# Inner-norm powers on GpSimd: one operation of 24 columns against four of 6 in successive slots

**Profile.** One profiled execution on the slowest core, in us unless ns is written; L12 is line 12 of the kernel. 1 busy time (PEld: TensorE's weight loads), 2 busy tenths in 40 slices (PEclk: granted clock), 3 DMA queues, 4 the chain that ended last, 5 costly groups with the idle time before them and its releaser, 6 DMA issues.

```text
span 1786.7 us, 33706 instructions
## 1 busy us (share of the span) xinstructions
PE 1510.0 (85%) x12653; PEld 869.4 (49%) x12717; DVE 1349.2 (76%) x2739; ACT 956.5 (54%) x2049; POOL 728.1 (41%) x848
## 2 busy tenths in 40 slices
PE   1978994799998989898989898989898989898862
PEld 1447782445554545454545454545454545454431
DVE  1347664887889898989888888888888888887433
ACT  0233331156666666666666565656566656565740
POOL 1013324323545453545454545444444444433432
PEclk9989885899999999999999999999999999999995
DMA  6800003432223233333323332223232323230000
GB/s 125 153 0 1 1 1 39 50 46 39 30 32 41 39 40 42 37 42 38 41 38 41 39 41 33 41 33 41 32 41 33 41 32 41 33 41 2 6 5 4
DMA packets 68036, 64.95 MB, mean 36 GB/s; under 512 B 31361, under 2 KB 67138, under 8 KB 67202
## 3 DMA queue, kind: packets, MB, share of 16 engines
q1 hardware_dynamic: 59548, 60.70, 25.2%
q10 hardware_dynamic: 8326, 2.10, 0.6%
HBM read 12.38 MB, written 2.90 MB: 9 GB/s over the span
## 4 chain that ended last, share of the span: by engine, by line
PE 48%; DVE 30%; ACT 8%; issue 6%; POOL 6%; SPq 2%; DMA 1%; POOLq 0%; ACTq 0%; DVEq 0%
PE PS L1378 11%; DVE NM L978 10%; PE PS L1340 8%; PE PS L1355 7%; PE PS L1390 4%; POOL S L567 4%; ACT PT L680 3%; PE PS L1258 2%; PE PS L1408 2%; DVE NP L978 2%; PE PS L1226 2%; DVE OT L1007 2%; PE PS L1485 2%; PE PS L1358 2%; DVE Y L1125 1%
## 5 line engine op out<-in xcount | busy, mean ns | idle before, releaser
L680 ACT ACTIVATE PT<-PS 128x392 f32<-128x392 f32 (+3 forms) x1408 | 690.2, 522 | 286.1 <-PE PS L1340 274.7
L978 DVE TENSOR_REDUCE NM<-PS 128x1 f32<-128x452 f32 (+4 forms) x1216 | 690.2, 587 | 163.3 <-PE PS L1355 105.5
L1355 PE MATMUL PS<-KA,QA 125*128 125x452 bf16 (+5 forms) x2048 | 490.9, 292 | 64.4 <-DVE NM L978 28.2
L1340 PE MATMUL PS<-QA,KA 128*128 128x392 bf16 (+3 forms) x1344 | 460.4, 345 | 65.8 <-ACT PT L680 59.0
L505 POOL TENSOR_SCALAR_AFFINE_SELECT PT<-PT 128x512 f32<-128x512 f32 (+1 forms) x384 | 249.1, 658 | 373.9 <-ACT PT L680 372.4
L1378 PE MATMUL PS<-PT,VA 128*32 128x196 f32 (+4 forms) x5120 | 305.9, 366 | 0.4 <-POOL PT L505 0.4
L1355 PEld LDWEIGHTS PS<-KA,QA 125*128 125x128 bf16 (+1 forms) x2048 | 181.5, 100 | 204.4 <-DVE NM L978 93.4
L1340 PEld LDWEIGHTS PS<-QA,KA 128*128 128x128 bf16 (+1 forms) x1408 | 143.7, 103 | 251.1 <-ACT PT L680 162.7
L1358 PE MATMUL PS<-MASKB,IDB 128*128 128x128 bf16 (+3 forms) x896 | 226.7, 253 | 0.0
L1378 PEld LDWEIGHTS PS<-PT,VA 128*32 128x32 f32 x5120 | 138.0, 109 | 151.2 <-issue 124.1
L567 POOL TENSOR_TENSOR S<-S,HALF 128x24 f32<-128x24 f32 x32 | 137.0, 4282 | 2.7
(11 more groups left out here) (223 smaller groups left out, 1879.0 us busy)
## 6 DMA issues: line engine op xcount, KB each, us to landing
QA<-Q SPq DMA_DIRECT2D x192, 177.0 KB, 6.4
X<-in_x SPq DMA_DIRECT2D x48, 196.0 KB
KA<-K SPq DMA_DIRECT2D x128, 44.2 KB, 6.8
KA<-K2B SPq DMA_DIRECT2D x64, 44.2 KB, 7.0
MT<-MK SPq DMA_DIRECT2D x64, 44.2 KB, 4.6
out<-OUT SPq DMA_DIRECT2D x16, 160.0 KB
H<-in_txt ACTq DMA_DIRECT2D x6, 256.0 KB
QA<-NT SPq DMA_DIRECT2D x32, 33.2 KB
```

The lines of the kernel that those rows point to most:

```text
L680: act.activation(PT[j][0:r, e0:e0 + ne, lo - j * P:lo - j * P + w], PS[0:r, ring_bank(S_BANKS, p, slot), 0:ne * w].rearrange("p (e w) -> p ...
L978: dve.tensor_reduce(dst, PS[0:r, ring_bank(M_BANKS, 1 - p, slot), 0:ne * w].rearrange("p (e w) -> p e w", e=ne), AX.X, ALU.max, negate=Tru ...
L1340: pe.matmul(PS[0:r, ring_bank(S_BANKS, p, slot), 0:ne * w], KA[p][:, n, j * P:j * P + r], QA[p][:, h0:h0 + ne, lo:lo + w], start=True, sto ...
L1355: mm = pe.matmul(bank[:, e * w:(e + 1) * w], QA[q][0:P - MROWS, n * EXPERTS + e0 + e, s0:s0 + r], KA[q][0:P - MROWS, n, lo:lo + w], start= ...
```

**Old kernel.**

| | before |
|---|---|
| median of 3 runs | 1797.12 us |
| lowest to highest | 1790.67 to 1797.96 us |
| the profiled execution | 1788.46 us |
| its span in the profile | 1786.7 us |
| mean granted TensorE clock | 0.954 |
| busy PE, DVE, ACT, POOL | 85%, 76%, 54%, 41% |
| chain that ended last: PE, DVE, ACT, POOL | 48%, 30%, 8%, 6% |
| GpSimd's 24-column powers (L567), 32 of them | 137.0 us busy, 4282 ns mean |

**Reference program.**

```python
    def layernorm(x, g, b):
        m = jnp.mean(x, axis=-1, keepdims=True)
        v = jnp.mean((x - m) ** 2, axis=-1, keepdims=True)
        return (x - m) / jnp.sqrt(v + EPS) * g + b
    ...
    scores = jnp.einsum('bnesd,bntd->bnest', q, k) * d ** 0.5 + causal
    att = jax.nn.softmax(scores, axis=-1)
    qkv = jnp.einsum('bnest,bntd->bnesd', att, v)
    ...
    mixed = jnp.einsum('bnsed,bnse->bnsd', out.reshape(b, nh, s, ne, d), gs)
    resid = sx[jnp.arange(nh), jnp.arange(nh)]
    hn = layernorm(mixed + resid, ln_g, ln_b)
    f_n = jnp.transpose(hn, (0, 2, 1, 3)).reshape(b, s, h)
    fx = f_n.reshape(b, s, nh, d)
    ...
    hx = jnp.where(pm, 0.0, hx @ fc2_w.T + fc2_b)
    hx = layernorm(hx + fx, fnorm_g, fnorm_b)
```

**Modification.** GpSimd's power of the 24 columns (4 heads x 6 tiles) becomes four powers of the 6 columns of one head each. The first stays in slot `at + 4` behind the epsilon, the others stand in slots `at + 5` to `at + 7`, within a slot after the query split and before the mask. Each raises the semaphore by one, and VectorE's multiply in slot `at + 8` waits for all four.

```diff
--- before.py
+++ after.py
@@ -564,7 +564,11 @@
                                 pool.tensor_scalar(S1[:, v, :], S1[:, v - 1, :], 1.0 / D, INNER_EPS, ALU.mult, ALU.add
                                                    ).then_inc(S(f"{name}_eps"), 1)
                                 pool.wait_ge(S(f"{name}_eps"), b + 1)
-                                pool.tensor_tensor(S1[:, v + 1, :], S1[:, v, :], NEG_HALF, ALU.pow).then_inc(S(f"{name}_rstd"), 1)
+                            for n in range(HEADS):
+                                if slot == at + n:
+                                    k6 = slice(n * TILES, (n + 1) * TILES)
+                                    pool.tensor_tensor(S1[:, v + 1, k6], S1[:, v, k6], NEG_HALF[:, 0:TILES], ALU.pow
+                                                       ).then_inc(S(f"{name}_rstd"), 1)
                         if slot == SLOTS - 1:
 
                             done(pool, "fgate", b + 1)
@@ -1024,7 +1028,7 @@
                         dve.wait_ge(S(f"{name}_squared"), b + 1)
                         stage(dve.reduce_sum(S1[:, v - 1, :], GL[:, :, :, :].rearrange("p k e g -> p k (e g)"), AX.X), f"{name}_var")
                     if slot == at + NORM_LAG:
-                        dve.wait_ge(S(f"{name}_rstd"), b + 1)
+                        dve.wait_ge(S(f"{name}_rstd"), HEADS * (b + 1))
                         stage(dve.tensor_tensor(YC[:, :, :], YC[:, :, :], s1(v + 1), ALU.mult), f"{name}_norm")
                     if slot == at + NORM_LAG + 1:
                         done(dve, f"{name}_norm", b + 1)
```

**Effect.** Slower: a run takes 4.1% more time than it did.

The changed kernel takes 1869.36 us (median of 4, 1863.38 to 1872.29) against 1795.73 us for the kernel before (median of 4): 73.6 us more, a ratio of 1.041 with a 95% interval of 1.0375 to 1.0444. The profiled execution took 1869.24 us, with a span of 1867.5 us and a mean granted TensorE clock of 0.936 (0.954 before).

What follows compares the result with a forecast made beforehand. Bound by a TensorE, VectorE and ScalarE loop with one GpSimd handover; 37 us (first norm, nearly all) plus half to nearly all of 53 us (second) gives about 70 us on 1797: 1866 us, range 1822 to 1893.

Steps and rivals of the forecast that it cites:

- That the power had no slack: In both inner norms, GpSimd's 24-column power ends with almost no slack before VectorE's multiply; multiply starts 922.52 and 953.73 us.
- That the pieces cost more than one power: On GpSimd, four 6-column powers take about 5.6 us with gaps, against 4.18 us for one: 1.4 us more.
- That work between the pieces delays the last one: GpSimd's in-order mask (first norm) and query remainder (second) make the last piece about 2.3 and 3.3 us later.
- That half to nearly all of the second delay reaches the end: Second norm: of 16 x 3.3 = 53 us, half to nearly all counts, as three banks of maxima keep TensorE running awhile.
- That TensorE's clock stays full: In the stretch where the change acts, TensorE's granted clock is full and is expected to stay so.
- The strongest way to the other side: VectorE catches up between its maxima, earlier masks and remainders shorten other waits; time stays about 1795 us; within 0.5% 0.07.

**Why the prediction of about 70 us more was right, and where its steps missed.**

The main cause: VectorE's multiply in each inner norm waits for GpSimd's power, with next to no slack, and it now waits for the last of four pieces, which ends 1.63 us later in the first norm and 2.54 us in the second. VectorE stands still for it (76.2 us in 32 waits, 15.4 us in 5 before), and TensorE waits for VectorE's banks. In the last three of the 16 batches the delays are smaller, so the two handovers grew by 61 us in all, of the 73.6 us measured. The rest is mostly TensorE's clock, which falls behind these waits, about 15 us as an estimate, and a multiply that now runs beside a mask, less what VectorE catches up.

**That the power had no slack.** The prediction read this from the starts: the multiply began as the power ended in the first norm, and within 0.1 us of it in the second. It held: with the four pieces in the first norm alone the multiply came 1.63 us later and the kernel took 26.9 us more, and with them in the second alone 2.54 us and 53.8 us. That the first is so near 16 x 1.63 = 26 us, "nearly all" as predicted, is partly luck. At the full clock VectorE caught up 0.47 us behind that multiply (25.16 us in place of 25.63 us to the next norm's sum), and behind 6 of the first 13 such waits the clock fell and cost 1.0 to 1.2 us, which cancelled it.

**That the pieces cost more than one power.** The prediction took 5.6 us for four against 4.18 us, 1.4 us more. Measured are 1.31 us a piece without gaps, 5.24 us, so about 1.1 us more. (In the second norm the one power took 4.45 us and the four pieces 5.51 us, also 1.1 us more.) With all four pieces in one slot, both norms together lost 2.18 us a batch and the kernel 41.5 us. (The pieces have a quarter of the columns and take 1.31 of 4.17 us, so part of a power's time does not depend on its columns.)

**That work between the pieces delays the last one.** It held in kind, and was sized too high. The prediction put a mask of 0.9 us in the first norm and a query split of 2.0 us in the second; they took 0.60 us and 0.50 + 0.86 us with 0.1 us between. The durations of before had been read at other moments, against other work of VectorE (the split at 0.86 + 1.15 us), and did not carry over to the new place. So the direct delays were 1.63 and 2.54 us and not 2.3 and 3.3 us: 67 us and not 90 us for 16 such batches, and 61 us with the last three as they were. (By the prediction's own terms, 1.4 and 2.0 us, the second would have been 3.4 us.)

**That half to nearly all of the second delay reaches the end.** All of it did, and more: with that norm's power alone in pieces the kernel lost 53.8 us, for handovers that grew by 36 us over the 16 batches. The three banks of maxima did not cover it; TensorE stood 2.77 us for them in one batch.

**That TensorE's clock stays full.** This step was wrong. Behind TensorE's wait in the second norm the granted clock was 0.57 over 4 us, after 1.68 us of work in the 4 us before, and a matmul of 452 columns took 0.53 to 0.56 us in place of 0.36 us. The Trainium skill, page "TensorE: Matmul & The Clock Gate", section "What's actually happening", has two states of this clock, 1.2 and 2.4 GHz; by them 452 columns would take 452/1.2 - 452/2.4 ns, 0.19 us, longer at the lower one, an estimate, and the trace's 0.17 to 0.20 us agrees. The stretch from the second multiply to the next batch grew by 1.16 us. With the pieces in the second norm alone the clock did not fall behind two of the first 13 waits, and there the stretch grew by 0.26 and 0.29 us only, beside a multiply that now runs beside a mask (0.98 us, 0.56 us before). So about 0.9 us of the 1.16 us goes with the clock. With the pieces in the first norm alone the same wait of TensorE, 2.09 us, came with a fall and without, and the stretch behind it was 1.0 to 1.2 us longer with it. By these figures the 13 falls in the second norm and the 3 in the first cost some 15 us in the changed kernel, an estimate.

So the sum came out at 70 us from terms that were 23 us too high in the delays, a discount on the second that did not exist, and a clock loss and a collision that were left out. Its terms, 37 us and half to nearly all of 53 us, span 64 to 90 us, and 70 us is near their low end. The time was met through errors that cancel in part.

**The strongest way to the other side,** that VectorE catches up and that earlier masks and splits pay for the wait, is seen in small: behind the first multiply 0.47 us of the 1.63 us came back where the clock stayed full, as VectorE's short steps were stretched less by GpSimd's (a cast took 0.17 us for 0.40 us, the mask of the norm's output 0.58 us for 0.79 us). With the falls of the clock 0.28 us was left on average (25.63 to 25.35 us), about 4 us of the whole. Slack had to be made by hand: with the first norm's multiply three slots later, the wait for its pieces was gone, and the pieces cost 12 us there in place of 27 us. In that pair of kernels, then, about 15 of the first norm's 27 us went away with VectorE's wait and the falls of the clock behind it, and 12 us stayed, mostly in the stretch in which VectorE's elementwise steps ran beside GpSimd's later masks and splits (0.99 us for the multiply in place of 0.55 us).

**What to carry to other kernels.**

Before an operation is cut into pieces on an in-order engine, ask who waits for the last piece: if the consumer needs all of them, what stands between the pieces in that engine's order is added to the wait, and each piece brings its fixed share again. A cut can help only where the first pieces are used early, or where the work between them is what somebody waits for; no run here tested either. And look for slack by the gap between the end of an operation and the start of its consumer, in several batches; the list of waits alone had only 5 of these 32 powers, though most of a delay of any of them went to the end.

**What the runs showed of the hardware.**

- VectorE's multiply of 128 x 384 f32 with both inputs in SBUF took 0.55 us where no mask was under way and 0.98 to 0.99 us beside a GpSimd mask, in the timeline looked at ending 0.41 us behind the mask's end; VectorE's reductions of 128 x 392, which read PSUM, took 0.50 to 0.57 us wherever they stood. The Trainium skill, page "SBUF — State Buffer", section "SBUF: two separate sides", has an exclusive lock on a port pair shared by VectorE with two SBUF inputs and a GpSimd operation that reads SBUF, under which the one that starts second blocks; the stretched multiplies agree, one 0.12 us behind a mask's start and one 0.05 us behind a split's. The collision can fall on GpSimd instead: the first step of its query split took 0.50 us in one place and 1.35 us in another, with two of VectorE's operations from SBUF beside it, the multiply at its 0.55 us.
- Behind a wait of 2.77 us of TensorE the granted clock fell (0.57 in the next 4 us), and behind waits of one length the fall came in some batches and not in others of the same kernel: with the first norm alone in pieces TensorE waited 2.09 us and the clock fell behind it in 6 of the first 13 batches, with the second alone it waited 2.77 us or a little more and the clock fell in 11 of 13. A fall cost about 1 us of the batch.
- GpSimd's power took 4.17 us for 24 columns and 1.31 us for 6 (4.45 and, for the first piece, 1.60 us in the second norm): by the first two, about 0.16 us for each column more, and 0.36 us beside the columns.
